# A recommendation tower: a tenth table picked by one-hot matmuls for half of the samples

### What does this kernel compute?

```python
e = jnp.stack([tbl_0[ids[:, 0]], tbl_1[ids[:, 1]], ..., tbl_25[ids[:, 25]]], axis=1)   # 512 x 26 x 128
# tables of 1000, 1250, 12500 or 125000 rows, seven of them of 1000 and eleven of 1250
combined = jnp.concatenate([dense_features[:, None, :], sparse_features], axis=1)      # 512 x 27 x 128
interactions = jnp.einsum('bnd,bmd->bnm', combined, combined)
interactions_flat = interactions[:, _TRIU_I, _TRIU_J]                                  # 351 pairs
z = jnp.concatenate([dense_features, interactions_flat], axis=1)
h = jnp.concatenate([z, r_dense_features], axis=1)
h = jnp.maximum(h @ W_top1 + b_top1, 0.0)      # 607 -> 512
h = jnp.maximum(h @ W_top2 + b_top2, 0.0)      # 512 -> 256
y = h @ W_top3                                 # 256 -> 1
```

### What was edited?

The tenth table (the third of 1250 rows) is picked by one-hots for the samples of the third and fourth tile only, 256 columns instead of 512, and is still gathered for the first and second tile. The gathers are 66 instead of 68, and the lines 19 instead of 20; the order of the lines among the tiles' work is changed. The first tile's products wait for nine picked tables, the third tile's for the tenth. The ninth table's copy, which was in two pieces, is in one. ScalarE makes the high part of table 0 in two halves, the first ahead of its distances, and TensorE waits for the second half only at the middle chunk.

```diff
@@ -34,8 +34,9 @@
 ROWS_A_CHUNK = 125
 MOST_CHUNKS = 10
 CHUNK_COUNTS = (8, 10)
-DVE_CHUNKS = ((3, 6), (3, 6), (3, 6), (4, 7), (3, 6), (4, 7), (3, 6), (4, 8), (4, 7))
-PICKED = 9
+DVE_CHUNKS = ((3, 6), (3, 6), (3, 6), (4, 7), (3, 6), (4, 7), (3, 6), (4, 8), (4, 7), (4, 7))
+PICKED = 10
+FROM = 2
 RAW = 3
 
 
@@ -53,12 +54,25 @@
     K = ROWS_A_CHUNK
     chunks_of = [tables[f].shape[0] // K if tables[f].shape[0] % K == 0 else 0 for f in range(F)]
     picked = [f for c in CHUNK_COUNTS for f in range(F) if chunks_of[f] == c][:PICKED]
-    gathered_tables = [f for f in range(F) if f not in picked]
     A = len(picked)
+
+
+    def gathered_tables(t):
+
+        return [f for f in range(F) if f not in picked or (f == picked[-1] and t < FROM)]
+
+    def tiles_of(i):
+
+        return slice(FROM if i == A - 1 else 0, B // P)
+
+    def samples_of(i):
+
+        return slice(FROM * P if i == A - 1 else 0, B)
+
     assert A == PICKED and len(DVE_CHUNKS) == A and max(CHUNK_COUNTS) == MOST_CHUNKS and B * 4 <= 2048
     lines = []
     for t in range(TILES):
-        features = [1 + f for f in gathered_tables]
+        features = [1 + f for f in gathered_tables(t)]
         first = LINE - 1 if t == 0 else LINE
         alone = len(features) - (t == TILES - 1)
         lines += [(t, features[:first])]
@@ -135,12 +149,12 @@
     LAYER1 = ["folding2", "fold1", "layer1_0", "fold2", "layer1_1"]
     TILE_WORK = (
         ["part0", "line", "part1", "line", "part2", "dense", "part3",
-         "folding0", "folding1", "turn", "fold0", "copy", *LAYER1, "line", "layer1_2"],
+         "folding0", "folding1", "turn", "fold0", "copy", *LAYER1, "layer1_2"],
+        ["part0", "layer2_first", "part1", "layer2_last", "part2", "dense", "layer3", "line", "part3",
+         "folding0", "folding1", "turn", "turn", "fold0", "copy", *LAYER1, "copy", "layer1_2"],
         ["part0", "layer2_first", "part1", "layer2_last", "part2", "dense", "layer3", "line", "part3",
          "folding0", "folding1", "turn", "fold0", "copy", *LAYER1, "line", "layer1_2"],
-        ["part0", "layer2_first", "part1", "layer2_last", "part2", "dense", "layer3", "line", "part3",
-         "folding0", "folding1", "turn", "fold0", "copy", *LAYER1, "line", "layer1_2"],
-        ["layer2_first", "line", "layer2_last", "line", "part0", "part1", "dense", "layer3", "part2", "part3",
+        ["layer2_first", "line", "layer2_last", "part0", "part1", "dense", "layer3", "part2", "part3",
          *FOLDING, *LAYER1, "layer1_2"],
         ["layer2_first", "layer2_last", "layer3"],
     )
@@ -195,7 +209,7 @@
         ident_round = sb("ident_round", [P, P], F32R)
         dense_sb = sb("dense_sb", [P, TILES, D])
         dense_turned = sb("dense_turned", [P, TILES, P])
-        rows = sb("rows", [P, 2, F - A, D])
+        rows = sb("rows", [P, 2, F - A + 1, D])
         raw = sb("raw", [K, RAW, MOST_CHUNKS, D])
         high = sb("high", [K, RAW, MOST_CHUNKS, D], F32R)
         low = sb("low", [K, RAW, MOST_CHUNKS, D], F32R)
@@ -303,10 +317,7 @@
 
         def copy_picked(copy, i):
 
-            if i == A - 1:
-                copy(turned[:, 0, :, 1 + picked[i]], ps_picked[i % 2][:, 0, :]).then_inc(picked_act, 1)
-                return copy(turned[:, 1:TILES, :, 1 + picked[i]], ps_picked[i % 2][:, 1:TILES, :])
-            return copy(turned[:, :, :, 1 + picked[i]], ps_picked[i % 2][:, :, :])
+            return copy(turned[:, tiles_of(i), :, 1 + picked[i]], ps_picked[i % 2][:, tiles_of(i), :])
 
         def diagonals(k):
 
@@ -388,7 +399,7 @@
                     pool.wait_ge(ids_loaded, 16)
                 if t >= 2:
                     pool.wait_ge(turned_ps, 1 + lines_of(t - 1))
-                for i, f in enumerate(gathered_tables):
+                for i, f in enumerate(gathered_tables(t)):
                     pool.indirect_dma_start(
                         rows[:, t % 2, i, :], None, tables[f],
                         bass.IndirectOffsetOnAxis(ids_sb[:, t, f:f + 1], 0),
@@ -404,8 +415,8 @@
                     pe.wait_ge(onehot_dve, 2 * (i - 1))
                     pe.wait_ge(onehot_act, i - 1)
                 one = ident_round[:, picked[i]:picked[i] + 1].to_broadcast([P, P])
-                pe.matmul(ps_ids_dve[i % 2], one, ids_round[:, :], start=True, stop=True).then_inc(ids_ps_dve, 1)
-                pe.matmul(ps_ids_act[i % 2], one, ids_round[:, :], start=True, stop=True).then_inc(ids_ps_act, 1)
+                pe.matmul(ps_ids_dve[i % 2][:, samples_of(i)], one, ids_round[:, samples_of(i)], start=True, stop=True).then_inc(ids_ps_dve, 1)
+                pe.matmul(ps_ids_act[i % 2][:, samples_of(i)], one, ids_round[:, samples_of(i)], start=True, stop=True).then_inc(ids_ps_act, 1)
 
             def pick_part(i, part):
                 c_all = chunks_of[picked[i]]
@@ -416,19 +427,21 @@
                         pe.wait_ge(low_ready, 2 * i + 2)
                     if part is high and c == 0:
                         pe.wait_ge(onehot_dve, 2 * i + 1)
+                    if part is high and i == 0 and c == c_all // 2:
+                        pe.wait_ge(high_ready, 2)
                     if part is high and c == dve_chunks(i)[0]:
                         pe.wait_ge(onehot_dve, 2 * i + 2)
                     if part is high and c == dve_chunks(i)[1]:
                         pe.wait_ge(onehot_act, i + 1)
-                    mm = pe.matmul(ps_picked[i % 2][:, :, :].rearrange("d t b -> d (t b)"), part[:, i % RAW, c, :],
-                                   onehot[:, i % 2, c, :],
+                    mm = pe.matmul(ps_picked[i % 2][:, tiles_of(i), :].rearrange("d t b -> d (t b)"),
+                                   part[:, i % RAW, c, :], onehot[:, i % 2, c, samples_of(i)],
                                    start=(c == 0 and part is high), stop=(c == c_all - 1 and part is low))
                 return mm
 
             def pick_high(i):
                 if i >= 2:
                     wait_picks(pe, i - 1)
-                pe.wait_ge(high_ready, i + 1)
+                pe.wait_ge(high_ready, i + 2 if i else 1)
                 pick_part(i, high)
 
             def pick_low(i):
@@ -448,17 +461,17 @@
                     wait_lines(pe, k - 1)
                 for i, f in enumerate(features):
                     mm = pe.transpose(line_bank(k)[:, i, :],
-                                      rows[:, t % 2, gathered_tables.index(f - 1), :], ident[:, :])
+                                      rows[:, t % 2, gathered_tables(t).index(f - 1), :], ident[:, :])
                 mm.then_inc(turned_ps, 1)
 
             def interact(u):
                 t, part = divmod(u, PARTS)
                 if part == 0:
                     if t == 0:
+                        wait_picks(pe, A - 1)
+                        pe.wait_ge(ones_ready, 1)
+                    if t == FROM:
                         wait_picks(pe, A)
-                        pe.wait_ge(ones_ready, 1)
-                    if t == 1:
-                        wait_picks(pe, A + 1)
                     wait_lines(pe, lines_of(t + 1))
                     if t >= 1:
                         pe.wait_ge(z_ready, FOLD_K * t)
@@ -471,7 +484,7 @@
 
             def layer1_dense(t):
                 if t == 0:
-                    wait_picks(pe, A + 1)
+                    wait_picks(pe, A)
                     pe.wait_ge(w_dense_summed, 1)
                 else:
                     pe.wait_ge(h1_act, t)
@@ -570,6 +583,11 @@
                 c = chunks_of[picked[i]]
                 copy(high[:, i % RAW, 0:c, :], raw[:, i % RAW, 0:c, :]).then_inc(high_ready, 1)
 
+            def split_high_half(half):
+                c = chunks_of[picked[0]] // 2
+                part = [slice(0, K), 0, slice(half * c, (half + 1) * c)]
+                copy(high[*part, :], raw[*part, :]).then_inc(high_ready, 1)
+
             def distances(i):
 
                 act.wait_ge(ids_ps_act, i + 1)
@@ -578,7 +596,7 @@
                 c_all = chunks_of[picked[i]]
                 c_dve = dve_chunks(i)[-1]
                 for c in range(c_dve, c_all):
-                    last = nc.scalar.activation(onehot[:, i % 2, c, :], ps_ids_act[i % 2][0:K, :],
+                    last = nc.scalar.activation(onehot[:, i % 2, c, samples_of(i)], ps_ids_act[i % 2][0:K, samples_of(i)],
                                                 ACT.Abs, bias=minus_row_of[c_all][:, c:c + 1])
                 last.then_inc(distance_act, 1)
 
@@ -586,14 +604,16 @@
                 c_all = chunks_of[picked[i]]
                 c_dve = dve_chunks(i)[-1]
                 act.wait_ge(distance_act, i + 1)
-                part = onehot[:, i % 2, c_dve:c_all, :]
+                part = onehot[:, i % 2, c_dve:c_all, samples_of(i)]
                 nc.scalar.activation(part, part.bitcast(F32), ACT.Relu, bias=1.0, scale=-1.0).then_inc(onehot_act, 1)
 
             nc.scalar.dma_start(ids_by_row[:, :], ids_by_table[:, :]).then_inc(ids_by_row_loaded, 16)
```

(12 more changed lines are left out.)

### Where does the old version spend its time?

How to read it: one execution, slowest core, us unless ns; L and a number is a source line. 1 busy time by engine, 2 the same in 40 slices (tenths; PEclk the granted TensorE clock), 3 DMA queues, 4 the chain that set the end, 5 groups by cost and what they waited for, 6 DMA issues and landing times.

```text
span 108.5 us, 3438 instructions
## 1 busy us (share of the span) xinstructions
PE 93.5 (86%) x1486; PEld 77.0 (71%) x1486; DVE 58.4 (54%) x73; ACT 61.5 (57%) x113; POOL 68.5 (63%) x78
## 2 busy tenths in 40 slices
PE   0749999999999997999995999979999686774992
PEld 0437888888888785878783988759986685663980
DVE  2699999999999999990005111170112510215112
ACT  4488899999999999970822531065013640302320
POOL 3768677877777777777777777777777774000000
PEclk9999999999999999999999999999999999999999
DMA  2999983868697993212221212221222221000000
GB/s 59 258 240 240 233 237 91 249 138 253 131 263 187 270 350 102 65 30 55 56 66 53 54 48 54 62 65 48 54 53 50 59 68 48 0 6 6 0 6 1
DMA packets 6754, 11.69 MB, mean 108 GB/s; under 512 B 2867, under 2 KB 3891, under 8 KB 6739
## 3 DMA queue, kind: packets, MB, share of 16 engines
q1 hardware_dynamic: 4524, 6.96, 24.5%
q0 software_dynamic: 2176, 4.46, 17.4%
q10 hardware_dynamic: 39, 0.05, 0.1%
HBM read 11.46 MB, written 0.00 MB: 106 GB/s over the span
## 4 chain that ended last, share of the span: by engine, by line
POOL 60%; issue 20%; PE 11%; DMA 4%; DVE 2%; POOLq 1%; ACT 0%
POOL rows L392 60%; PE ps_mlp L501 2%; PE ps_pairs L468 2%; DMA rows<-in_tbl_dram,ids_sb 2%; DMA ids_sb<-in_ids_dram 2%; POOLq L182 1%; PE ps_mlp L480 1%; PE ps_fold L520 1%; PE ps_out L520 1%; PE ps_out L531 1%; DVE z L692 1%; PE ps_turn L450 1%; PE ps_out L514 1%; PE ps_fold L514 0%; DVE h L712 0%
## 5 line engine op out<-in xcount | busy, mean ns | idle before, releaser
L392 POOL DMA_INDIRECT rows<-in_tbl_dram,ids_sb x68 | 67.5, 992 | 21.6 <-issue 20.4
L658 DVE TENSOR_TENSOR onehot<-ps_pairs,row_of 125x1536 fp32r<-125x1536 f32 (+1 forms) x18 | 34.0, 1895 | 1.0 <-PE ps_pairs L407 1.0
L423 PE MATMUL ps_mlp<-onehot,high 125*128 125x512 f32 x76 | 21.9, 431 | 2.3 <-ACT high L564 1.7
L564 ACT ACTIVATE turned<-ps_turn 128x128 f32<-128x128 f32 (+3 forms) x33 | 16.1, 561 | 12.5 <-PE ps_turn L450 12.4
L423 PEld LDWEIGHTS ps_mlp<-onehot,high 125*128 125x128 f32 x76 | 14.4, 203 | 6.7 <-ACT high L564 2.4
L423 PE MATMUL ps_mlp<-onehot,low 125*128 125x512 f32 x76 | 19.0, 393 | 0.0
L423 PEld LDWEIGHTS ps_mlp<-onehot,low 125*128 125x128 f32 x76 | 14.3, 188 | 3.2
L468 PE MATMUL ps_pairs<-turned 128*27 128x27 f32 x1024 | 13.3, 193 | 2.2 <-issue 2.1
L468 PEld LDWEIGHTS ps_pairs<-turned 128*27 128x27 f32 x1024 | 11.1, 104 | 4.8 <-issue 2.1
L564 ACT ACTIVATE turned<-ps_mlp 128x512 f32<-128x512 f32 (+2 forms) x10 | 10.8, 1104 | 3.6 <-PE ps_mlp L423 3.6
L647 DVE TENSOR_TENSOR low<-raw,high 125x512 fp32r<-125x512 f32 (+1 forms) x18 | 12.7, 712 | 0.0
(11 more groups left out here) (47 smaller groups left out, 70.7 us busy)
## 6 DMA issues: line engine op xcount, KB each, us to landing
raw<-in_tbl_dram SPq DMA_DIRECT2D x7, 448.0 KB
raw<-in_tbl_dram SPq DMA_DIRECT2D x2, 560.0 KB
rows<-in_tbl_dram,ids_sb POOLq DMA_INDIRECT x68, 2.9
w_dense<-in_W_top_dram SPq DMA_DIRECT2D x2, 256.0 KB, 5.4
w<-in_W_top_dram SPq DMA_DIRECT2D x1, 512.0 KB, 7.1
raw<-in_tbl_dram SPq DMA_DIRECT2D x7, 52.0 KB
w_pairs<-in_W_top_dram SPq DMA_DIRECT2D x14, 26.0 KB
dense_sb<-in_r_dense_features_dram SPq DMA_DIRECT2D x1, 256.0 KB, 6.0
```

The costliest lines, as they stand in the source:

```text
L392: pool.indirect_dma_start(rows[:, t % 2, i, :], None, tables[f], bass.IndirectOffsetOnAxis(ids_sb[:, t, f:f + 1], 0),).then_inc(gathered[l ...
L423: mm = pe.matmul(ps_picked[i % 2][:, :, :].rearrange("d t b -> d (t b)"), part[:, i % RAW, c, :], onehot[:, i % 2, c, :], start=(c == 0 an ...
L564: return nc.scalar.activation(dst, src, ACT.Copy)
L658: nc.vector.tensor_tensor(onehot[:, i % 2, c0:c1, :], ps_ids_dve[i % 2][0:K, :].unsqueeze(1).to_broadcast(n), row_of[c_all][:, c0:c1].unsq ...
```

### What were the times without the change?

| what | value |
|---|---|
| time, median of 3 runs (lowest to highest) | 112.1 us (111.12 to 112.67) |
| profiled execution, its time; span of its trace | 110.51 us; 108.5 us |
| TensorE matmuls (PE), busy | 93.5 us (86%) |
| TensorE weight loads (PEld), busy | 77.0 us (71%) |
| VectorE (DVE), busy | 58.4 us (54%) |
| ScalarE (ACT), busy | 61.5 us (57%) |
| GpSimd (POOL), busy | 68.5 us (63%) |
| chain that ended last, by engine | POOL 60%, issue 20%, PE 11%, DMA 4%, DVE 2% |
| granted TensorE clock | 1.00 |

### What happened to the run time?

Run time went up by 2.0%.

The kernel became about 2% slower: 113.8 us median of 4 runs (111.68 to 115.03) against 111.61 us of the kernel before (110.67 to 112.67), a ratio of 1.0196 with a 95% interval of 1.0107 to 1.0284. The profiled execution took 113.05 us with a span of 111.2 us, against 110.51 and 108.5 before. The granted clock over the span was 0.985 in it and 1.00, 0.97 and 0.985 in the other three; the run at 1.00 was the shortest, 111.68 us with a span of 109.8. The ratios of the experiments compare fast runs alone, those within 1.5% of the fastest of their kernel.

A forecast was written before the change was run, and what follows sets the result against it. Gathers were taken to bound the end, TensorE about 1 us behind; with two gone, TensorE's 3.4 us of added work put the last products 0.8 us later, less 0.3 us for the halves: about +0.5 us, 112.5 us, range 110.8 to 114.0.

The forecast's parts named there:

- A loss over 2%: Strongest way to slower: added matmuls keep 0.2 us each, one-hots and copies late from ScalarE, 114.9 us; chance 0.10.
- Gathers then bind nothing.: At the last tile, with two gathers removed, TensorE's products begin at 94.5 us and the gathers no longer hold it.
- fills about 0.4 us of waiting: On TensorE, turning two lines in a row was said to use about 0.4 us of its waiting.
- the forecast's delay of 3.0 us: TensorE was to reach the last tile 3.0 us after 90.35 us, at 93.35 us, after added work and filled waiting.
- the last landing after the change near 88.8 us: End of GpSimd's chain: two gathers fewer, 2 x 1.24 = 2.5 us, so the last lands near 88.8 us.
- The faster case of 108 to 109 us: TensorE's waits absorb the added picking, giving 108 to 109 us; faster by over 2% had chance 0.10.
- all 3.4 us of added work: On TensorE: pick matmuls 2.9 us, two id matmuls 0.3 us and two more transposes 0.25 us, together 3.4 us.
- +0.5 us: Sum for the whole kernel: last tile's products 0.8 us later, table 0's halves gaining 0.3 us; called no change.
- 0.145 us each, 2.9 us: On TensorE in the picking: twenty added pick matmuls of 256 columns, about 0.145 us each, 2.9 us in all.
- from 3.4 to 1.1 us: TensorE from the second layer's first half to the last tile's products: 3.4 us to become about 1.1, the stall gone.
- 94.5 were forecast: On TensorE, the last tile's products were to begin at 94.5 us, 0.8 us later than before.
- 0.3 us of gain: Start of picking: table 0's halves bring TensorE's first pick forward by at most 1.70 us, credited with 0.3 us.

### Why was the prediction right in its time and wrong in a step that decided the outcome?

The time forecast was 112.5 us, between 110.8 and 114.0, most likely no change; measured were 113.8 us and a ratio of 1.0196 (1.0107 to 1.0284). The range held it, at its upper end, but by its width and not by its sum: that the time fell inside is luck. A loss over 2%, which the interval includes, had been given a chance of only 0.10, and the loss has a cause that the forecast ruled out.

**The main cause: the new order of the lines.** The change turns the fourth tile's first line as a second turn within the second tile's folding. That line needs gather 54 of 66, which was issued at 73.73 us and landed 2.5 us later; TensorE was there at 73.60 and waited 2.68 us. Then its granted clock fell to 0.56 and 0.76 of 2.4 GHz in the stretches from 77.5 to 80.0 and 82.5 us, which is mostly its lower level of 1.2 GHz, and 24 matmuls of layer 1 took 4.68 us instead of the 3.0 to 3.1 they take at the higher level. The experiments bear it out. Two kernels with the tenth table, and with table 0's high part in one piece as before the change, differ only in where this line is turned: the one with the new order is at 1.0276 of the kernel before (1.018 to 1.0372), the one with the line a tile later at 1.0056 (0.9999 to 1.0114). On TensorE's timeline the stretch from the second tile's products to the last tile's took 31.47 us in the changed kernel and 32.20 in the first of these two, and 28.79 in the second; with the line a tile later and the halves kept it took 28.28. The times of that last pair point the same way, 1.0196 (1.0107 to 1.0284) and 1.0083 (0.999 to 1.0176), but their intervals overlap. And with the wait filled by 24 extra transposes on TensorE the clock stayed at 1.00 up to the last tile and the 24 matmuls of layer 1 took 3.11 us. The lower clock is not in every execution: in one of the changed kernel's four runs the granted clock was 1.00 over the whole span, and that run was the shortest, 111.68 us. The Trainium skill, "TensorE: Matmul & The Clock Gate", Part 1, says that the array's clock is gated to half, 1.2 GHz, when the engine has been idle. The trace agrees here: the fall came behind a wait of 2.68 us and not behind filler work.

**The step that failed: "Gathers then bind nothing."** The forecast said this of TensorE and the gathers once two gathers are gone, and it counted the second turn in a row as a gain that "fills about 0.4 us of waiting"; that turn waited 2.68 us. The forecast priced the gathers only at their end, 2.5 us earlier than before, and that held in direction: the last of 66 is issued at 88.70 us where the last of 68 was at 90.00, only 1.3 us earlier, as gathers up to the end of the picking took longer (the two at 49.77 and 51.53 us took 1.46 and 1.90 us instead of the usual 0.94). But GpSimd issues one every 1.25 us from the start to the end, so every line has an earliest time of its own, and the change moves a line of the fourth tile a whole tile forward. That line was not held against its gather. Held against it in the trace before, it would have shown a wait, but a short one. The 54th gather was issued there at 72.53 us:

```profile
72.53 0.94 POOL L392 DMA_INDIRECT rows<-in_tbl_dram,ids_sb  x1 [0.31 <-issue]
```

With the 2.55 us that the transfer at 88.75 us took in that trace it lands near 75.1, an estimate. TensorE was done at 71.60 us with the line that now comes just ahead of it, and the forecast's delay of 3.0 us makes that 74.6: a wait of about 0.5 us. The rest of the 2.68 us is that gather 54 was issued 1.2 us later than before (73.73) and that TensorE was 1.0 us ahead of 74.6 (73.60). The third line turned in the first tile's work waited for its gathers too, 0.80 us at 61.24. The Trainium skill, "DMA: Bandwidth & Descriptors", Anatomy of one DMA, gives a transfer issued by GpSimd about 2.0 us of fixed cost, mostly for its completion. This case's rows show 2.50 and 2.55 us from issue to the turn's release, so the issue time alone is not when a line is ready.

**Small misreadings.** The transfer that begins at 88.75 us before was taken for the last gather's, which put the last landing after the change near 88.8 us. It is the 67th's, the last of the line of four; the 68th was issued at 90.00, and after the change the last was issued at 88.70 and so lands near 91.2 by the 2.50 us above. This did no harm, as the line that needs it was turned at 95.96. The faster case of 108 to 109 us is below what the forecast's terms give: with all 3.4 us of added work absorbed, its +0.5 us becomes -2.9, which is 109.2 us.

**What held: the work added to TensorE, and why no gain came.** Twenty matmuls of 256 columns were put at 0.145 us each, 2.9 us; they took 2.47 us, 0.12 each. The stretch ahead of the last tile was to shrink from 3.4 to 1.1 us, and took 0.9. With only the fourth tile's first line turned a tile later, the last tile's products began at 94.52 us, where 94.5 were forecast, and the time was 1.0083 of the kernel before (0.999 to 1.0176), against a forecast of 0.5 us more. So what the gathers gave went where the forecast said, into TensorE's added picking. That 94.5 is met so closely is partly luck: in that execution the nine tables ahead of the tenth ended 1.22 us later than before (52.65 against 51.43), which the forecast did not have, and the twenty matmuls and the tiles behind them took less than it gave them. With the line moved and the tenth table's matmuls issued twice, 2.4 us more, the last tile's products came 2.12 us later, and no line after the picking waited for its gathers: behind the picking TensorE is the bound, and GpSimd's shorter chain is off the path.

**What was wrong in sign but small: table 0's halves.** The change makes them ahead of and behind ScalarE's distances, and they were given 0.3 us of gain, with VectorE and ScalarE taken to pace the picking; the row this was read from has TensorE's matmuls busy for the full 10 us as well. TensorE's first pick did begin 0.9 us earlier (6.10 against 7.02), but ScalarE now waits for table 0's transfer ahead of the distances, and VectorE came to the second table 0.26 us later (8.96 against 8.70), and 1.04 us later in a kernel with the halves where the table arrived at 6.10 us (9.65, against 8.61 with one piece and an arrival at 6.07). In the time this is not resolved: with the line moved, 1.0083 with the halves and 1.0056 without, with intervals that overlap.

**What stays open.** With the same order put into the kernel before, the time rose to 1.0406 (1.0281 to 1.0532), more than the change itself cost. In its profiled execution the last tile's products began 4.2 us later than before, but 3.4 of them had come up ahead of the first line that was moved: a late end of the picking (53.26 against 51.43), and the lower clock in the first tile. The early line waited only 0.59 us. So that run doesn't say what the order costs by itself, and why the clock fell in it isn't settled.

### What carries over to other kernels?

A serial queue that is busy from the start to the end gives each consumer its own earliest time, the issue plus the time to landing; when a change moves a consumer forward, hold that consumer against its own entry, not the end of the queue against the end of the kernel. On TensorE a wait can be paid for twice, once as idle time and again as a lower clock behind it (2.68 us and about 1.6 us in the profiled execution here), so work that can be done at once belongs in a place that waits anyway, and work that must wait belongs where it has surely arrived. When two engines reach the end within 1 us of each other, shortening one by moving work to the other can be expected to bring about that 1 us at most; here, with the line a tile later, it brought nothing that the time resolves (1.0083 and 1.0056 of the kernel before, with and without the halves).

### What did the runs show of the hardware that was not expected?

The last tile has an idle time of TensorE without any releaser in the profile, and it differs between the profiled executions: 0.87 us before the change (96.91 to 97.78 us on the chain), 0.24 us after it and 0.68 us with the line a tile later and the high part in one piece, but 1.15 and 1.48 us with 24 extra transposes, and 0.95 and 1.89 us with 20 extra matmuls, all far from where the extra instructions stand. What it waits for was not found, so the times of those two kernels are more than the cost of their edits.

Much the same waits brought the lower clock in one execution and not in another. Ahead of the first tile's layer 1 the kernel before waited 0.51, 0.35 and 0.34 us, and 8 matmuls took 1.13 us at a granted clock of 1.00. With only later lines reordered in it, it waited 0.49, 0.35 and 0.35 us at the same place, and they took 2.05 us, with a granted clock of 0.50 from 62 to 64 us.

The arrival of the first table differed between executions, with the same transfers ahead of it: the half ahead of the distances began at 5.42 us in one and at 6.10 and 6.23 us in two others, and what waits for it first on ScalarE and VectorE moves with it.
